# Graph attention edges: sums of a node block kept in PSUM by parity and copied out by ScalarE, chunk steps placed between the long products

### What is the reference?

```python
qkv = (h @ W_qkv + b_qkv).reshape(n, 3, H, DH)          # H = 8 heads of DH = 32
q, k, v = (qkv[:, 0], qkv[:, 1], qkv[:, 2])
score = jnp.einsum('ehd,ehd->eh', q[dst], k[src]) * SCALE
mx = jax.ops.segment_max(score, dst, num_segments=n)
ex = jnp.exp(score - mx[dst])
denom = jax.ops.segment_sum(ex, dst, num_segments=n)
attn = ex / denom[dst]
msg = attn[:, :, None] * v[src]
h_new = jax.ops.segment_sum(msg, dst, num_segments=n)
```

### What does the change do?

In the attention edges the two PSUM banks now belong to even and odd windows. Matmuls add to the bank of their window without a start, and after every item ScalarE copies the bank over the window's sums in SBUF and writes zeros to the other bank. VectorE's two additions per group are gone. At the end of a chunk VectorE's rescaling reads the SBUF copy and writes the bank. TensorE's order in a step becomes: transposes of the one-hot matrix two groups ahead, sums of item 0, queries two groups ahead, sums of item 1. VectorE builds the one-hot matrix three groups ahead, and each of the chunk's small instructions stands between two of the long ones; the exponentials are asked for in place 2 of the chunk, where it was place 1. The number of the window is read as one stored sum of the group's two windows, from which both are worked out; the first layer's edges read it so too.

```diff
 class Core:
...
-    c.w_row = c.sb("w_row", [1, NI], I32)
+    c.g_row = c.sb("g_row", [1, NIG], I32)
     with ExitStack() as s:
...
                 v.tensor_copy(c.t_row[:, :], t_all[0:1, :]).then_inc(s_pick, 1)
-                v.tensor_copy(c.w_row[:, :], w_all[0:1, :]).then_inc(s_pick, 1)
+                v.tensor_tensor(c.g_row[:, :], w_all[0:1, 0:NI:JG], w_all[0:1, 1:NI:JG], ALU.add).then_inc(s_pick, 1)
...
 def item_values(eng, g, row, most):
 
     return [eng.value_load(row[0:1, bass.ds(g.n * JG + j, 1)], min_val=0, max_val=most) for j in range(JG)]
+
+
+def item_windows(eng, c, n):
+
+
+    both = eng.value_load(c.g_row[0:1, bass.ds(n, 1)], min_val=0, max_val=2 * (NW - 1))
+    return both >> 1, (both + 1) >> 1
 
 
 def window(t, n):
...
                     if real(g):
-                        wins = item_values(dve, g, c.w_row, NW - 1)
+                        wins = item_windows(dve, c, g.n)
                     for j in range(JG):
 
                         if real(g):
-                            to = c.agg[:, bass.ds(wins[j], 1), 0:D].rearrange("p a d -> p (a d)")
+                            to = c.sums[:, bass.ds(wins[j], 1), 0:D].rearrange("p a d -> p (a d)")
                             need(dve, s_dg, (s_agg, g.n + 1), (s_acc, g.n * JG + j), (s_zero, 1))
                             v.tensor_tensor(to, to, ap[g.slot][:, j * D:(j + 1) * D], ALU.add).then_inc(s_acc, 1)
                         if j == 0:
...
-    CHAIN = 7
+    CHAIN = 6
     with ExitStack() as s:
...
+        zero = c.sb("a_zero", [P, DM], F32, s)
         hot = c.x[:, :, :].rearrange("p t d -> p (t d)")[:, 0:R * IG * P].rearrange("p (s n) -> p s n", n=P)
         qp = [c.ps(f"a_q{p}", [P, IG * D], F32, s) for p in range(2)]
-        ap = [c.ps(f"a_agg{p}", [P, 512], F32, s) for p in range(JG)]
+        ap = c.ps("a_agg", [P, 2, 512], F32, s)
         hT = c.ps("a_hotT", [P, IG * P], F32, s)
...
-        names = ("idx", "hot", "hotT", "spread", "q", "prod", "score", "msg", "agg", "acc", "dgate", "agate")
-        s_idx, s_hot, s_ht, s_sp, s_q, s_pr, s_sc, s_msg, s_agg, s_acc, s_dg, s_ag = (c.sem("a_" + n) for n in names)
+        names = ("idx", "hot", "hotT", "spread", "q", "prod", "score", "msg", "agg", "acc", "dgate", "agate", "zero")
+        s_idx, s_hot, s_ht, s_sp, s_q, s_pr, s_sc, s_msg, s_agg, s_acc, s_dg, s_ag, s_zero = (c.sem("a_" + n) for n in names)
...
         four = lambda g: slice(g.slot * IG, (g.slot + 1) * IG)
+
+        bank = lambda w: ap[:, bass.ds(w & 1, 1), 0:DM].rearrange("p a d -> p (a d)")
+        other = lambda w: ap[:, bass.ds((w + 1) & 1, 1), 0:DM].rearrange("p a d -> p (a d)")
         with nc.Block() as block:
...
+                nc.gpsimd.memset(zero[:, :], 0.0).then_inc(s_zero, 1)
+
...
             @block.scalar
             def _(act):
                 act.preload_act_table_set("natural_log_exp_and_others")
+                act.wait_ge(s_zero, 1)
+                for p in range(2):
+                    nc.scalar.copy(ap[:, p, 0:DM], zero[:, :]).then_inc(s_zero, 1)
 
                 def step(at):
...
                     i = at(0)
-                    if i.place == 1 and closed(i.chunk - 1):
-                        ch = i.chunk - 1
+                    ch = i.chunk - 1
+                    if i.place == 2 and closed(ch):
+
                         need(act, s_ag, (s_df, ch + 1), (s_xT, ch))
                         nc.scalar.activation(exT[:, :], diff[:, :], ACT.Exp, scale=SCALE).then_inc(s_exp, 1)
-                        need(act, s_ag, (s_fl, ch + 1), (s_fi, 2 * ch))
+                        need(act, s_ag, (s_fl, ch + 1))
                         nc.scalar.activation(factor[:, :], fall[:, :], ACT.Exp, scale=SCALE).then_inc(s_f, 1)
                         need(act, s_ag, (s_xT, ch + 1))
                         t = 0
                         while t < CH // IG:
...
+                            to = at(t - 2 - CH // IG)
+                            k = min(CH // IG - t, R - to.slot)
+                            if real(to):
+                                n = min(k, NIG - to.n) if isinstance(to.n, int) else k
+                                last = nc.scalar.copy(rows[:, to.slot * IG:(to.slot + n) * IG, 2 * D:ROW],
+                                                      exs[:, t * IG * H:(t + n) * IG * H].rearrange("p (t h) -> p t h", h=H))
                             t += k
                         last.then_inc(s_ex, 1)
-                    if i.place == 2 and closed(i.chunk):
-
-                        need(act, s_ag, (s_df, i.chunk), (s_cs, 2 * i.chunk))
+                    h = at(2)
+                    if real(h):
+
+                        need(act, s_ag, (s_ht, h.n + 1), (s_q, h.n - 1))
+                        nc.scalar.copy(spread[:, h.pair, :, :].rearrange("p a n -> p (a n)"), hT[:, :]).then_inc(s_sp, 1)
+                    if i.place == 3 and closed(i.chunk):
+
+                        need(act, s_ag, (s_df, i.chunk), (s_fl, i.chunk), (s_ca, i.chunk))
                         nc.scalar.copy(new[:, :], c.new[:, bass.ds(i.chunk, 1), :].rearrange("p a n -> p (a n)")).then_inc(s_new, 1)
                         nc.scalar.copy(passes[:, :, :], c.passes[:, :, bass.ds(i.chunk, 1), :].rearrange("p w a t -> p w (a t)")).then_inc(s_new, 1)
...
+                        nc.scalar.copy(c.carried[:, 0, 0:1], c.carried[:, 0, CH:CH + 1]).then_inc(s_new, 1)
+                    m = at(-LAG)
+                    if real(m):
+
+                        wins = item_windows(act, c, m.n)
+                        for j in range(JG):
+                            need(act, s_ag, (s_agg, m.n * JG + j + 1))
+                            nc.scalar.copy(window(c.sums, wins[j]), bank(wins[j]))
+                            nc.scalar.copy(other(wins[j]), zero[:, :]).then_inc(s_acc, 1)
                 rounds(act, step, 4, LAG + 1, Edges)
 
             @block.tensor
             def _(pe):
                 mm, tr = nc.tensor.matmul, nc.tensor.transpose
+                pe.wait_ge(s_zero, 3)
+
+                def add_item(m, j, wins):
+
+                    need(pe, None, (s_msg, m.n + 1), (s_acc, m.n * JG + j), *([(s_rs, 2 * m.chunk + 2)] if m.place == 0 and j == 0 else []), own=True)
+                    for half in range(CT):
+                        t = m.slot * IG + j * CT + half
+                        last = mm(bank(wins[j]), hot[:, t, :], rows[:, t, D:ROW], start=False, stop=False, skip_group_check=True)
+                    last.then_inc(s_agg, 1)
 
                 def step(at):
                     i = at(0)
                     ch = i.chunk - 1
+                    g, m = at(2), at(-LAG)
                     if i.place == 0 and closed(ch):
 
-                        need(pe, None, (s_sc, min(i.n, NIG) if isinstance(i.n, int) else i.n), (s_rs, 2 * ch), own=True)
+                        need(pe, None, (s_sc, min(i.n, NIG) if isinstance(i.n, int) else i.n), (s_gr, ch), (s_ex, ch), (s_rs, 2 * ch), own=True)
                         tr(scT, sc[:, at(-1).cslot, :, :].rearrange("p t h -> p (t h)"), c.ident[:, :]).then_inc(s_sT, 1)
                     if i.place == 1 and closed(ch):
 
                         need(pe, None, (s_cs, 2 * ch + 2), own=True)
                         mm(carries[:, 0:2 * (CH + 1)], c.heads_of_row[:, :], c.carried[:, :, :].rearrange("p a t -> p (a t)"), start=True, stop=True).then_inc(s_ca, 1)
-                    g = at(1)
+                    if i.place == 2 and closed(ch):
+
+                        need(pe, None, (s_exp, ch + 1), own=True)
+                        tr(exs, exT[:, :], c.ident[:, :]).then_inc(s_xT, 1)
                     if real(g):
 
-                        wins = item_values(pe, g, c.w_row, NW - 1)
+                        queries = item_windows(pe, c, g.n)
+                        need(pe, None, (s_hot, g.n + 1), (s_sp, g.n), own=True)
+                        for j in range(IG):
+                            last = tr(hT[:, j * P:(j + 1) * P], hot[:, g.slot * IG + j, :], c.ident[:, :])
+                        last.then_inc(s_ht, 1)
+                    if i.place == 2 and closed(ch):
+
+                        need(pe, None, (s_fi, 2 * ch + 2), (s_ex, ch + 1), own=True)
+                        mm(grow, first[:, :], diag[:, :], start=True, stop=True).then_inc(s_gr, 1)
+                    if real(m):
+                        sums = item_windows(pe, c, m.n)
+                        add_item(m, 0, sums)
+                    if real(g):
+
                         need(pe, None, (s_sp, g.n + 1), (s_pr, g.n - 1), own=True)
                         for j in range(IG):
-                            last = mm(qp[g.pair][:, j * D:(j + 1) * D], spread[:, g.pair, j, :], window(c.q, wins[j // CT]), start=True, stop=True)
+                            last = mm(qp[g.pair][:, j * D:(j + 1) * D], spread[:, g.pair, j, :], window(c.q, queries[j // CT]), start=True, stop=True)
                         last.then_inc(s_q, 1)
-                    m = at(-LAG)
```

(147 more changed lines are left out.)

31 lines of the change are left out of this document (2 added, 29 removed).

### Where does the old version spend its time?

The page is one execution under the profiler, slowest core; times in us unless marked ns, Lnnn a source line. Parts: engine busy times, 40 slices in busy tenths (PEclk is TensorE's granted clock), DMA queues, the critical chain, the costliest instruction groups (busy, mean ns, idle before and its releaser), DMA issues. The chain is left out here.

```text
span 2493.7 us, 43366 instructions
## 1 busy us (share of the span) xinstructions
PE 1992.0 (80%) x11608; PEld 1724.9 (69%) x11609; DVE 1853.9 (74%) x3444; ACT 850.1 (34%) x1520; POOL 1108.0 (44%) x1036
## 2 busy tenths in 40 slices
PE   4699999999999969999767777777677777651698
PEld 3588888888888769999746565555555555431698
DVE  4699999999998566665464787878788788677564
ACT  2566666666664424444201111111111111010343
POOL 0477777777775460000011766656555566030200
PEclk8799999999999979999979889988998899785799
DMA  3333333333332020000033655545445455010100
GB/s 97 112 103 101 101 102 101 103 102 101 101 101 72 1 85 1 1 0 0 1 109 117 196 157 146 149 134 152 135 138 146 137 157 151 17 53 3 37 22 32
DMA packets 104786, 222.97 MB, mean 89 GB/s; under 512 B 19802, under 2 KB 58726, under 8 KB 104550
## 3 DMA queue, kind: packets, MB, share of 16 engines
q0 software_dynamic: 56320, 173.07, 24.2%
q1 hardware_dynamic: 48358, 48.68, 6.1%
HBM read 205.29 MB, written 16.38 MB: 89 GB/s over the span
## 5 line engine op out<-in xcount | busy, mean ns | idle before, releaser
L1395 POOL DMA_INDIRECT a_rows<-kv_table,a_idx x440 | 469.3, 1067 | 380.3 <-PE a_agg L1471 165.3
L312 POOL DMA_INDIRECT e_rows<-h_table,e_idx x440 | 518.2, 1178 | 195.5 <-issue 127.1
L1462 PE MATMUL a_q<-q,a_spread 128*128 x880 | 272.1, 463 | 116.2 <-ACT a_spread L1438 110.5
L1462 PEld LDWEIGHTS a_q<-q,a_spread 128*128 128x128 f32 x880 | 190.3, 227 | 164.1 <-issue 135.0
L571 PE MATMUL e_w<-w2h,e_hidl 128*128 128x256 f32 x880 | 234.3, 289 | 38.0 <-DVE e_msg L661 34.9
L1471 PE MATMUL a_agg<-a_rows,x 128*128 128x264 f32 x880 | 243.4, 425 | 23.1 <-DVE a_rows L1528 23.0
L1438 ACT COPY a_spread<-a_hotT 128x512 f32<-128x512 f32 x110 | 64.5, 586 | 503.6 <-PE a_hotT L1486 503.6
L1471 PEld LDWEIGHTS a_agg<-a_rows,x 128*128 128x128 f32 x880 | 186.7, 214 | 68.1 <-DVE a_rows L1528 21.2
L572 PE MATMUL e_w<-w2l,e_hidh 128*128 128x256 f32 x880 | 228.1, 282 | 0.0
L571 PEld LDWEIGHTS e_w<-w2h,e_hidl 128*128 128x128 f32 x880 | 166.2, 189 | 74.2 <-issue 63.0
L583 PE MATMUL e_agg<-e_msg,e_hot 128*128 128x256 f32 x880 | 207.9, 379 | 0.0
(11 more groups left out here) (342 smaller groups left out, 5042.6 us busy)
## 6 DMA issues: line engine op xcount, KB each, us to landing
e_ea<-in_eaT SPq DMA_DIRECT2D x220, 64.0 KB
e_rows<-h_table,e_idx POOLq DMA_INDIRECT x440
a_rows<-kv_table,a_idx POOLq DMA_INDIRECT x440, 3.7
kv_table<-q_kv SPq DMA_DIRECT2D x25, 256.0 KB, 2.0
m_stage<-in_m_w SPq DMA_DIRECT2D x16, 256.0 KB, 2.6
x<-in_x SPq DMA_DIRECT2D x1, 3200.0 KB, 13.1
h_table<-n_h SPq DMA_DIRECT2D x5, 640.0 KB, 3.3
x_table<-x SPq DMA_DIRECT2D x1, 3200.0 KB, 13.8
```

Of the source, the lines that this page charges most:

```text
L312: c.nc.gpsimd.indirect_dma_start(out=rows[:, g.slot4, j, :], out_offset=None, in_=table, in_offset=bass.IndirectOffsetOnAxis(ap=idx[:, g.s ...
L1395: nc.gpsimd.indirect_dma_start(out=rows[:, g.slot * IG + j, 0:2 * D], out_offset=None, in_=c.kv_dram, in_offset=bass.IndirectOffsetOnAxis( ...
L1462: last = mm(qp[g.pair][:, j * D:(j + 1) * D], spread[:, g.pair, j, :], window(c.q, wins[j // CT]), start=True, stop=True)
```

### What were the times without the change?

| | before |
|---|---|
| median time | 2497.39 us (3 runs, 2490.52 to 2498.13) |
| profiled execution | 2495.43 us, span 2493.7 us |
| TensorE (PE) busy over the span | 1992.0 us, 80% |
| VectorE (DVE) busy | 1853.9 us, 74% |
| ScalarE (ACT) busy | 850.1 us, 34% |
| GpSimd (POOL) busy | 1108.0 us, 44% |

### What did the forecast say?

VectorE was taken to bound the attention edges: 7.38 less 2.03 us, plus about 1 us given back, makes 6.4 us per group. Over 110 groups that gains 108 us, giving 2389 us, range 2335 to 2445 us.

### Did it help?

Change in run time: +2.7%.

The changed kernel takes 2563.48 us (median of 9 runs) where the kernel before takes 2497.76 us (10 runs): a ratio of 1.0268, with a 95% interval of 1.0249 to 1.0287. The profiled execution after has a span of 2561.3 us, 67.6 us more than before.

A forecast was written before the change was run, and what follows sets the result against it.

The forecast's parts named there:

- VectorE sets the pace: Attention edges: VectorE is the busiest engine, 315.8 of 400 us, against 293.1 for TensorE and 232.9 for GpSimd.
- its two additions and the waits ahead of them go: VectorE, attention edges: 0.85 us busy and 1.18 us idle per group removed, so 7.38 less 2.03 leaves 5.35 us.
- GpSimd and TensorE allow about 5.3 and 5.4 us per group: Attention edges: GpSimd's gathers need 5.3 us per group and TensorE's work 5.4, near VectorE's floor of 5.35.
- The allowance of 3 to 4 us per chunk: Attention edges: about 1 us per group given back, for exponentials behind ScalarE's copies and the chunk's chain crossing engines.
- sums of item 0 fill TensorE's wait for the spread copy: TensorE, attention edges: item 0's sums now fill the 65.8 us it waited for ScalarE's spread copy.
- The 7.38 us per group before: Attention edges before the change: 65 products in 480 us, one group every 7.38 us, about 812 us over 110 groups.
- The forecast gain: Attention edges: 110 groups times 0.98 us, or 108 us, with the other stages unchanged.
- The way to the other side that the forecast named: TensorE and ScalarE wait for each other every item, over 2 us per step, ending about 2510 us; slower: chance 0.04.

### Why the change made the kernel slower, where the forecast was 2389 us and faster

**The main cause.** Three times in each chunk of four groups VectorE needs a small result of another engine, and that engine reaches it only behind large steps that are late. These are the transposed scores, the tails (the maxima at the ends of the tiles, which carry a maximum on to the next tile) and the factor that rescales the sums, computed with the exponentials. The transposed scores and the tails stand in TensorE's queue behind the sums of both items, and the exponentials stand in ScalarE's queue behind its copies of both items. Scores and tails stood behind the sums before the change too, but there VectorE made the message ahead of its product, the sums hardly waited for it (6.7 us in 480 us), and VectorE waited 2.2 us for the tails and not at all for the scores. The change made three things later: the message, now behind the product and in the first step of a chunk behind the scan of the scores; the queries, now behind item 0, which waits for that message; and the exponentials, one step later and behind the copies. VectorE thus stood still three times per chunk, 9.4 us in all and 254.2 us over the stage, and that outweighed the additions and waits that went.

With the places of the small steps changed and the message put ahead of the product, and the same banks and copies, the kernel took 2420.9 us instead of 2563.5, and these three waits 99.5 us. Moving only the scores and tails ahead of item 1 gave 72.9 us, moving only the exponentials 85.9, and moving only the message 70.7. The banks have a part in it: with them in the order of before VectorE had the same three waits, 238.1 us, as the sums then waited 162.5 us for bank copies.

The Trainium skill says of the queues on its page "PSUM — Partial Sum Buffer", section "Engine vs sequencer instructions", that those of ScalarE, VectorE and GpSimd are strictly first in, first out, and that TensorE's matmuls start in program order. The trace agrees: exponentials whose input was ready at 1702.5 us started at 1706.27, just after the copies of item 1.

**That VectorE sets the pace, and that its two additions and the waits ahead of them go: right.** VectorE's work in the stage fell by 103.5 us (forecast: 0.85 us for each of 110 groups, 94 us) and the 123.7 us of idle ahead of the additions went (forecast: 1.18 us for each group, 130 us).

**That GpSimd and TensorE allow about 5.3 and 5.4 us per group: not reached, and so not tested.** The changed kernel took 7.55 us per group; with the steps reordered it took 6.22 us. TensorE's figure is not a fixed floor: in that kernel, at a granted clock of 0.97, it was busy 514.9 us over 109 groups, or 4.7 us per group.

**The allowance of 3 to 4 us per chunk, about 1 us per group, for exponentials behind the copies and for the chunk's chain between the engines: this is the step that failed.** The three waits took 9.4 us per chunk, and VectorE's idle time in the stage rose by 168 us net of what went. The forecast named the copies ahead of the exponentials, but gave no row for its allowance, and did not ask what those copies and the other small steps wait for. The crossing itself is short: the exponentials ended at 1706.58 us and their transpose began at 1706.64. What the small step costs is what stands ahead of it in the other engine's queue, and when that is released: item 0, queries and item 1, about 4.1 us of TensorE between the end of a message (1722.6 us) and the tails (1726.73). The new order could be read from the diff, and the durations of these steps from the trace before.

**That sums of item 0 fill TensorE's wait for the spread copy: right, but it was no gain.** That wait fell from 110.5 to 12.0 us. The wait for the one-hot matrix went too, 60.3 us before, with 30.2 us of unexplained wait ("issue") ahead of the same transposes in its place. TensorE waited instead 78.8 us for messages, 42.3 for the rescaling and 40.6 for the bank copies. Little of the filled wait can have lain on VectorE's path: in the kernel before VectorE never waited for queries, and 41.6 us for sums. Filling it with work that depends on VectorE put that dependence ahead of the queries and the small steps.

**The 7.38 us per group before: somewhat high, and harmless.** It came from 65 products in one window of 480 us. From the first to the last of 110 products it is 7.13 us. The forecast gain is a difference per group, additions and waits less the allowance, so this hardly bears on it.

**What the sum left out: the drain.** The last products leave items that are still to be summed. From the last product to the next stage it took 42.6 us before and 61.6 after. Towards its end the items follow each other with nothing between, and each waits for the copies of the one before (`a_agg` on TensorE is a sum, L1462 the copy out, L1463 the zeroes):

```profile
2246.33 2.12 PE L1476 MATMUL a_agg<-a_rows,x 128*128 128x264 f32 x4 [1.49 <-ACT a_agg L1463]
2248.82 0.38 ACT L1462 COPY sums<-a_agg  x1 [2.93 <-PE a_agg L1476]
2249.10 0.39 ACT L1463 COPY a_agg<-a_zero 128x264 f32 x1
...
2249.95 2.12 PE L1476 MATMUL a_agg<-a_rows,x 128*128 128x264 f32 x4 [1.49 <-ACT a_agg L1463]
```

An item then takes 3.6 us, 1.49 of it TensorE's idle time. With the banks alone, in the order of before, the drain was 58.0 us; with the order alone 41.4. So this part, 19.0 us of the loss, goes with the banks.

**The way to the other side that the forecast named, TensorE and ScalarE waiting for each other at every item, over 2 us per step and 2510 us in all: in the main not the mechanism.** In the changed kernel TensorE waited 40.6 us for bank copies over the whole run, far below 2 us in each of 110 steps. Its other half did happen: ScalarE's copies waited for the sums of item 1, and the exponentials stood behind them (84.3 us of VectorE's waits). Where the items stand side by side, the first half bites as well: the banks in the order of before took 2589.8 us, with 162.5 us of waits for bank copies. The Trainium skill's page "Perfetto Trace Analysis", section "Matmuls", advises rotating independent matmul groups through different banks, so that copying one out overlaps the next. Here the two items of a group mostly add to one window (25 windows for 220 items) and so to one bank, and cannot be rotated in this way; the trace shows what that costs, 1.49 us between items in the drain. Each half of the change alone was slower than before (banks 2589.8 us, order 2625.6 us), and each made the other cheaper: the order put queries between the two items, over the bank's copies, and the banks took the additions, and with them the wait for the sums, off VectorE.

**What stays open.** The best order tried still has 68.7 us of waits for the tails and 28.1 for bank copies ahead of the rescaling. How much time either costs was not tried. The best order was not run without the banks, so what the banks are worth in it is not known. Nor was the clock separated from the waits, as the last section tells.

### What carries over to other kernels?

When an engine's steps are reordered to fill a wait, list for each engine what its queue holds ahead of every small step that another engine waits for, and what releases the first of those. The wait comes from that work and its release, not from the short crossing between engines. A step need not move itself to come late: here it was enough that the work ahead of it was released later. Put the small steps of a serial chain ahead of bulk work that itself depends on the waiting engine. An accumulator that is kept over items saves the additions, but makes each item wait for the copy of the one before, so independent work has to stand between, and that work must not hold up the chain.

### What did the runs show of the hardware that was not expected?

TensorE's granted clock differed between orders of the same work, and not as its idle time did. In the stretch between the first and last product it was, as a part of full speed, 0.90 before, 0.88 after and 0.97 with the small steps and the message moved. The same matmuls were busy 590.0 us after and 514.9 us with those steps moved, so part of what that order gives back may be the clock. But the banks in the order of before had 0.96 in this stretch, with TensorE idle for 306 of 852.8 us, where it was idle for 208 of 777.4 us before at 0.90. That kernel was slower than any with the change's banks and order, so a high clock alone does not make the stage short, and which part of the gain is the clock's stays open.

Within 25 us of the changed kernel eight query matmuls took 1.89 us in two of the steps, and 2.85 and 2.77 us in two others. In the slow steps the sums ahead had waited 1.13 and 1.51 us, but in the fast ones 0.98 and 1.69 us, so the wait just ahead does not tell which it will be. Through the drain of the changed kernel the granted clock was 0.50, the lower level (1.2 of 2.4 GHz), and four matmuls of a sum took 2.12 us, where the fastest of the running stage took 1.05 us. There each sum stood behind 1.49 us of idle time.
